# Attention context in four column strips of the array: values stationary, denominators by a second matmul, context turned by TensorE

**Profiler page.** The page is one execution under the profiler, slowest core; times in us unless marked ns, Lnnn a source line. Parts: engine busy times, 40 slices in busy tenths (PEclk is TensorE's granted clock), DMA queues, the critical chain, the costliest instruction groups (busy, mean ns, idle before and its releaser), DMA issues.

```text
span 119.1 us, 2199 instructions; the slowest of 8 cores (117.3 to 119.1 us)
## 1 busy us (share of the span) xinstructions
PE 111.1 (93%) x827; PEld 103.8 (87%) x827; DVE 62.3 (52%) x181; ACT 53.1 (45%) x98; POOL 40.7 (34%) x80
## 2 busy tenths in 40 slices
PE   4958999999997999999999999999999998999991
PEld 3737879999987988889899999899999998899990
DVE  3318385249941397986813088766223915823311
ACT  7636285987187503473943222547522252024200
POOL 6524939219779990623500003500000152000000
PEclk9996799999999999999999999999999999999999
DMA  3999978200021144200100024411010000110011
GB/s 92 172 287 362 229 156 240 116 0 3 11 55 40 37 97 102 66 0 6 44 0 0 6 55 100 110 43 44 0 50 0 0 0 24 29 44 0 0 44 44
DMA packets 5964, 8.06 MB, mean 68 GB/s; under 512 B 1055, under 2 KB 4512, under 8 KB 5826
## 3 DMA queue, kind: packets, MB, share of 16 engines
q1 hardware_dynamic: 5954, 7.93, 25.0%
HBM read 4.91 MB, written 1.05 MB: 50 GB/s over the span
## 4 chain that ended last, share of the span: by engine, by line
PE 64%; DVE 15%; ACT 6%; DMA 6%; issue 3%; POOL 2%; SPq 1%; ACTq 0%; POOLq 0%; DVEq 0%
DMA bt<-maskT 6%; PE fb L823 5%; PE fb L796 5%; PE fb L825 5%; PE fb L824 5%; PE fb L797 5%; PE fb L798 5%; PE sc L747 4%; PE sc L736 3%; PE fb L805 3%; PE mx L632 2%; PE sc L657 2%; PE sc L659 2%; DVE sc L1010 2%; PE mx L633 2%
## 5 line engine op out<-in xcount | busy, mean ns | idle before, releaser
L1075 DVE SCALAR_TENSOR_TENSOR hl<-fb,hh 128x512 fp32r<-128x512 f32 x16 | 11.0, 686 | 16.2 <-ACT hh L523 16.2
L823 PE MATMUL fb<-wo,hh 128*128 128x256 f32 x64 | 18.7, 292 | 0.4 <-DVE hl L1075 0.4
L523 ACT ACTIVATE hh<-fb 128x512 fp32r<-128x512 f32 x16 | 9.5, 596 | 20.6 <-PE fb L805 20.6
L796 PE MATMUL fb<-x1h,wi 128*128 128x256 f32 x64 | 18.5, 288 | 0.0
L825 PE MATMUL fb<-wo,hl 128*128 128x256 f32 x64 | 18.0, 281 | 0.0
L824 PE MATMUL fb<-wo,hh 128*128 128x256 f32 x64 | 18.0, 281 | 0.0
L797 PE MATMUL fb<-x1l,wi 128*128 128x256 f32 x64 | 18.0, 281 | 0.0
L798 PE MATMUL fb<-x1h,wi 128*128 128x256 f32 x64 | 17.9, 280 | 0.0
L343 POOL TENSOR_TENSOR ve<-mv,eps 128x2 f32<-128x2 f32 x3 | 0.6, 200 | 36.5 <-DVE mv L1038 36.5
L823 PEld LDWEIGHTS fb<-wo,hh 128*128 128x128 f32 x64 | 12.0, 188 | 0.8 <-DVE hl L1075 0.6
L824 PEld LDWEIGHTS fb<-wo,hh 128*128 128x128 f32 x64 | 12.1, 189 | 0.1
(11 more groups left out here) (146 smaller groups left out, 272.1 us busy)
## 6 DMA issues: line engine op xcount, KB each, us to landing
xt<-x SPq DMA_DIRECT2D x4, 256.0 KB, 8.5
wi_raw<-wiT SPq DMA_DIRECT2D x2, 512.0 KB, 8.7
wo_raw<-woT SPq DMA_DIRECT2D x1, 1024.0 KB, 14.8
qs<-qh SPq DMA_DIRECT2D x16, 64.0 KB, 2.0
y<-x SPq DMA_DIRECT2D x8, 128.0 KB, 1.7
qs<-ql SPq DMA_DIRECT2D x8, 64.0 KB, 2.0
lb_raw<-lowT SPq DMA_DIRECT2D x1, 392.0 KB
kb_raw<-kbundle SPq DMA_DIRECT2D x1, 384.0 KB, 6.9
```

Source lines behind the costliest of these rows:

```text
L523: act.activation(hh[:, 2 * i:2 * i + 2, :], pairs_of(fb[i]), ACT.Relu).then_inc(hh_done.sem, 1)
L796: pe.matmul(out, wi[:, 0, k, c], x1h[:, f % 2, k, :], start=k == 0, stop=False)
L823: pe.matmul(o, hh[:, i, c], wo[:, i, 0, :], start=i == 0, stop=False)
L1075: dve.scalar_tensor_tensor(hl[:, 2 * i:2 * i + 2, :], pairs_of(fb[i]), 0.0, hh[:, 2 * i:2 * i + 2, :].bitcast(F32), ALU.max, ALU.subtract) ...
```

**Old kernel.**

| what | value |
|---|---|
| time, median of 3 runs | 120.18 us (119.81 to 120.36) |
| time of the profiled execution | 120.83 us |
| its span on the slowest core (core 1) | 119.1 us; the other cores 117.3 to 118.1 us |
| granted TensorE clock, mean | 0.985 on core 1, 0.997 to 1.000 on the others |
| busy: PE / PE weight load | 111.1 us (93%) / 103.8 us (87%) |
| busy: DVE / ACT / POOL | 62.3 us (52%) / 53.1 us (45%) / 40.7 us (34%) |
| share of the chain that ended last | PE 64%, DVE 15%, ACT 6%, DMA 6%, issue 3% |

**Reference program.**

```python
# x: (16, 512, 256), ctx_1024: (16, 64, 256), mask (16, 512, 64), all float32; 16 heads of 16
def attention(hq, hk, mask, Wq, bq, Wk, bk, Wv, bv):
    q, k, v = split_heads(hq @ Wq.T + bq), split_heads(hk @ Wk.T + bk), split_heads(hk @ Wv.T + bv)
    scores = einsum("bhqd,bhkd->bhqk", q / sqrt(16), k) + ((1.0 - mask) * -10000.0)[:, None]
    return merge_heads(einsum("bhqk,bhkd->bhqd", softmax(scores), v))

def ffn(x):                       # 8 experts of rank 4, the top one per token
    top1 = argmax(x @ gate_W.T + gate_b)
    base = x @ wi_W.T + wi_b      # 256 -> 1024
    inter = relu(base + (x @ lora_A[top1].T) @ lora_B[top1].T)
    return inter @ wo_W.T + wo_b  # 1024 -> 256

x = x + tanh(g_xattn[0]) * attention(layernorm(x), ctx_1024, mask, ...)
x = x + tanh(g_ffn[0]) * ffn(layernorm(x))
```

**Change tried.** The operands of the value step change places. The values of a pair of heads (128 keys x 32 columns, float32) are stationary and pT (128 keys x 256 tokens) is moving, so that a matmul writes 32 partitions; the four pairs of a half (g) go to partitions 0, 32, 64 and 96 of bank sc[0]. A second set of matmuls with the same moving operand and a stationary matrix of ones and zeros (sums) writes the denominators, each repeated for the 16 features of its head, to bank sc[1]. Per part there are 16 float32 matmuls of 256 moving columns where there were 16 of 34. VectorE takes the reciprocal of all of sc[1] (128x512) and multiplies it with sc[0] into cT; TensorE transposes cT back in four 128x128 blocks into sc[1]; VectorE adds x from there. The order of the steps on TensorE, ScalarE and VectorE is changed around these. The diff:

```diff
@@ -49,7 +49,6 @@
 STK = MROW + H
 LLOW = ER + 1
 LK = TERMS * ER + 2
-VW = HD + 1
 GW = E + ER
 
 C_BK, C_BQ, C_TG, C_G, C_GB = 0, KT, 2 * KT, 2 * KT + 2, 2 * KT + 2 + KT * GW
@@ -108,7 +107,8 @@
         kml = sb("kml", [P, NB, KT, HT, SK], F32R)
         kbd = sb("kbd", [P, NP, 2, SK], F32R)
         hot = sb("hot", [P, H, SK], F32R)
-        vv = sb("vv", [P, NB, NP, 2, VW])
+        vv = sb("vv", [P, NB, NP, 2, HD])
+        sums = sb("sums", [P, 2, HD])
 
 
         ident = sb("ident", [P, P])
@@ -135,7 +135,8 @@
 
         nm = sb("nm", [P, U, NT, H])
         pT = sb("pT", [P, 2, NP, T])
-        rs = sb("rs", [P, U, NT, H])
+        rs = sb("rs", [P, KT * T])
+        cT = sb("cT", [P, KT * T])
 
 
         st1, mv1 = sb("st1", [P, U, NT, 6]), sb("mv1", [P, U, NT, 2])
@@ -172,8 +173,8 @@
         y_out = sem("y_out")
 
 
-        const_done, clear_done, ones_done, ident_done, one_hot = (
-            sem(n) for n in ("const_done", "clear_done", "ones_done", "ident_done", "one_hot"))
+        const_done, clear_done, sums_clear, ones_done, ident_done, one_hot = (
+            sem(n) for n in ("const_done", "clear_done", "sums_clear", "ones_done", "ident_done", "one_hot"))
         both_done, vone_done = sem("both_done"), sem("vone_done")
         bt_done, bT_hi, bT_done = sem("bt_done"), sem("bT_hi"), sem("bT_done")
         tanh_done, wob_done, gA_hi, gA_done = (sem(n) for n in ("tanh_done", "wob_done", "gA_hi", "gA_done"))
@@ -194,7 +195,7 @@
         smax_full, smax_done = Events(sem("smax_full"), 2 * NT), Events(sem("smax_done"), 2 * NT)
         mT_full, mT_done = Events(sem("mT_full")), Events(sem("mT_done"), NQ)
         sT_full, pT_done = Events(sem("sT_full"), NQ), Events(sem("pT_done"), NQ)
-        pv_full, rs_done, on_done, x1_done = (Events(sem(n), NT) for n in ("pv_full", "rs_done", "on_done", "x1_done"))
+        pv_full, rs_done, cT_done, cx_full, x1_done = (Events(sem(n)) for n in ("pv_full", "rs_done", "cT_done", "cx_full", "x1_done"))
         stat2, aggr2, x1b_done = (Events(sem(n), NT) for n in ("stat2", "aggr2", "x1b_done"))
         var2, rstd2, shift2 = Events(sem("var2"), 2, first=1), Events(sem("rstd2"), first=1), Events(sem("shift2"), first=1)
         first_var, first_rstd, first_shift = (sem(n) for n in ("first_var", "first_rstd", "first_shift"))
@@ -373,6 +374,7 @@
             pool.memset(hot[:, :, :].bitcast(F32), 0.0).then_inc(clear_done, 1)
             pool.memset(mr[:, :, :].bitcast(F32), 0.0).then_inc(clear_done, 1)
             pool.memset(vv[:, :, :, :, :], 0.0).then_inc(clear_done, 1)
+            pool.memset(sums[:, :, :], 0.0).then_inc(sums_clear, 1)
             pool.memset(uc[:, :, :].bitcast(F32), 0.0).then_inc(clear_done, 1)
             pool.memset(gb_b[:, :], 0.0).then_inc(clear_done, 1)
             pool.wait_ge(const_done, 8)
@@ -433,7 +435,7 @@
                 for b in range(NB):
                     for h in range(2):
                         src = v_ps[b * SK:(b + 1) * SK, :].rearrange("p (j h d) -> p j h d", j=NP, h=2)[:, :, h, :]
-                        act.activation(vv[h * SK:(h + 1) * SK, b, :, h, 0:HD], src, ACT.Copy,
+                        act.activation(vv[h * SK:(h + 1) * SK, b, :, h, :], src, ACT.Copy,
                                        scale=tg[b * SK:(b + 1) * SK, 0:1]).then_inc(v_done, 1)
 
             def gate_weight_high():
@@ -542,14 +544,14 @@
             split_queries(1)
             wi_high(1)
             bias_high(1, later_cols)
-            split_x(2)
             gate_weight_high()
             lowrank_weight()
+            split_x(2)
+            normalize_x1(0, 0)
+            normalize_x1(0, 1)
             first_rows(1)
             wo_high(0)
-            normalize_x1(0, 0)
             probabilities(1, 0)
-            normalize_x1(0, 1)
             probabilities(1, 1, 2, 3)
             split_x1(0)
             split_queries(2)
@@ -641,7 +643,7 @@
                         if u == 0:
                             pe.wait_ge(kl_done, KT)
                         elif u > 1:
-                            x1_done.wait(pe, u - 1, i)
+                            x1_done.wait(pe, u - 1)
                     elif u > 1:
                         smax_done.wait(pe, u, i - 2)
                     if u == 1:
@@ -721,32 +723,31 @@
                                          qs[0:STK, j, :], start=False, stop=j % 2 == 1)
                     last.then_inc(sT_full.sem, 1)
 
-            def first_values(a, t, *banks):
-                for i in banks:
-                    if i == 0 and t == 0:
-                        if a == 0:
-                            pe.wait_ge(vone_done, 2)
-                            smax_done.wait(pe, 0)
-                    if i == 0 and a > 0:
-                        x1_done.wait(pe, a - 1, t)
-                    if t == 0:
-                        pT_done.wait(pe, a, i)
-                    for j in (2 * i, 2 * i + 1):
-                        v = vv[:, 0, j, :, :].rearrange("p h v -> p (h v)")
-                        last = pe.matmul(sc[t][:, j * 2 * VW:(j + 1) * 2 * VW], pT[:, a % 2, j, t * P:(t + 1) * P], v, start=True, stop=True)
-                    if i == NQ - 1:
-                        last.then_inc(pv_full.sem, 1)
-
-            def values(a, i):
-                if i == 0:
-                    pT_done.wait(pe, a)
-                pT_done.wait(pe, a, i)
-                for t in range(NT):
-                    for j in (2 * i, 2 * i + 1):
-                        v = vv[:, by_batch(a), j, :, :].rearrange("p h v -> p (h v)")
-                        last = pe.matmul(sc[t][:, j * 2 * VW:(j + 1) * 2 * VW], pT[:, a % 2, j, t * P:(t + 1) * P], v, start=True, stop=True)
-                    if i == NQ - 1:
-                        last.then_inc(pv_full.sem, 1)
+            def values(a, g):
+                if g == 0:
+                    if a == 0:
+                        pe.wait_ge(vone_done, 2)
+                        pe.wait_ge(v_done, 2 * NB)
+                        smax_done.wait(pe, 0)
+                    x1_done.wait(pe, a - 1)
+                    if a >= PARTS:
+                        pT_done.wait(pe, a)
+                pT_done.wait(pe, a, 2 * g + 1)
+                for out, at_once in ((sc[0], None), (sc[1], sums[:, :, :])):
+                    for r in range(PT):
+                        j = g * PT + r
+                        v = vv[:, by_batch(a), j, :, :] if at_once is None else at_once
+                        last = pe.matmul(out[r * PR:(r + 1) * PR, g * T:(g + 1) * T], v.rearrange("p h d -> p (h d)"), pT[:, a % 2, j, :],
+                                         start=True, stop=True)
+                if g == KT - 1:
+                    last.then_inc(pv_full.sem, 1)
+
+            def turn_context(a):
+                cT_done.wait(pe, a)
+                for t in range(NT):
+                    for g in range(KT):
+                        last = pe.transpose(sc[1][:, t * D + g * P:t * D + (g + 1) * P], cT[:, g * T + t * P:g * T + (t + 1) * P], ident[:, :])
+                last.then_inc(cx_full.sem, 1)
 
             def turn_x1(a):
                 if a == 0:
@@ -850,34 +851,33 @@
             first_scores(0, 3)
             first_maxima(0, 2, 3)
             queries(1, 0, 1)
-            first_values(0, 0, 0, 1, 2, 3)
-            scores_for_max(1, 0, 1)
+            values(0, 0)
+            values(0, 1)
+            scores_for_max(1, 0, 1, 2, 3)
+            turn_context(0)
             turn_x(2)
-            scores_for_max(1, 2, 3)
-            first_values(0, 1, 0, 1, 2, 3)
             first_scores(1, 0, 1)
             turn_max(1)
             first_scores(1, 2, 3)
             first_maxima(1, 0, 1, 2, 3)
-            first_values(1, 0, 0, 1)
             turn_x1(0)
-            queries(2, 0)
-            first_values(1, 0, 2, 3)
-            queries(2, 1)
-            first_values(1, 1, 0, 1)
+            values(1, 0)
+            queries(2, 0, 1)
+            values(1, 1)
             gate(0, 0)
             gate(0, 1)
-            for i in range(0, FT, 2):
+            hidden_base(0, 0)
+            turn_context(1)
+            for i in range(2, FT, 2):
                 hidden_base(0, i)
             turn_lowrank(0)
-            first_values(1, 1, 2, 3)
             first_hidden(0)
             scores_for_max(2, 0)
             first_hidden(1)
             scores_for_max(2, 1)
             first_hidden(2)
+            turn_x1(1)
             scores_for_max(2, 2)
-            turn_x1(1)
             first_hidden(3)
             scores_for_max(2, 3)
             output(0, 0, quarter(0))
@@ -897,14 +897,13 @@
             output(0, 1, quarter(3))
             hidden(1, 0)
             values(2, 0)
+            queries(3, 0, 1)
             values(2, 1)
-            queries(3, 0, 1)
             hidden(1, 1)
-            values(2, 2)
-            values(2, 3)
             hidden(1, 2)
             hidden(1, 3)
             output(1, 0, quarter(0))
+            turn_context(2)
```

(63 more changed lines are left out.)

**Forecast.** TensorE, busy for 93% of the span, was taken to bound the kernel. Value step and turn at 4.1 us for 3.42 us, 0.7 us more in each of four parts, added 2.7 us: 122.9 us, range 116.0 to 125.8 us.

**Effect.** Run time went up by 13.6%.

| what | before | after |
|---|---|---|
| time, median of 3 runs | 120.18 us (119.81 to 120.36) | 136.3 us (135.78 to 137.39) |
| ratio to before | | 1.136, 95% interval 1.1245 to 1.1481 |
| time of the profiled execution | 120.83 us | 135.78 us |
| its span on the slowest core | 119.1 us (core 1) | 134.0 us (core 5) |
| granted clock, by core | 0.985 to 1.000 | 0.936 to 0.974 |

The kernel became 16.1 us slower. The prediction was 122.9 us, with 116.0 to 125.8 us as its range.

A forecast was written before the change was run, and what follows sets the result against it.

The forecast's parts named there:

- VectorE's reciprocal grows from 16 columns, 0.17 us, to 512, but ... VectorE is half idle: VectorE, each part: wider reciprocal, but two multiplications and two additions become one of each; no time was added.
- the prediction's whole sum: TensorE's value step and turn back: 4.1 us for 3.42 us, 0.7 us more in each of four parts, 2.7 us.
- The sum's 4.1 us a part: TensorE, each part: 16 float32 matmuls over 256 columns plus four transposes take 4.1 us, where 3.42 us was taken before.
- the 0.215 us of the prediction: TensorE: one instruction of a float32 matmul over 256 moving columns, from the values projection's four instructions in 0.86 us.
- The prediction's own way to four strips at once: TensorE's value step: 16 matmuls in four rounds, 1.72 us, 2.2 us with the turn; saves 1.2 us a part, about 116 us.
- The rival without any overlap: TensorE's value step: strips do not overlap, 6.9 us and the turn cost 3.9 us a part, about 136 us; no own chance.
- The turn back: TensorE, after the value step: four added transposes per part, priced by four such instructions that took 0.44 us.
- The places where TensorE goes into strips and out of them: TensorE, around the value matmuls: may cost what is in flight, 0.16 us in at most 16 places, up to 2.6 us more.

**Why the prediction was wrong: the reciprocal of the repeated denominators.**

**The main cause.** The change writes every denominator 16 times, so that VectorE takes the reciprocal of 128x512 elements per part where it took two of 128x16. One such reciprocal takes 3.35 us, and it stands between the value matmuls and the transposes that turn the context back. TensorE waits in front of these for the normalized context: 10.6 us in four waits, with a granted clock of 0.50 to 0.53 in 10.9 us behind three of them on the slowest core. With the reciprocal replaced by a copy of the same size (0.68 us), the time fell from 136.3 to 125.7 us, with half of its columns replaced to 129.6 us, and with such a reciprocal of x added to the kernel before, and nothing else, it rose from 120.5 to 138.7 us.

**The step that failed: "VectorE's reciprocal grows from 16 columns, 0.17 us, to 512, but ... VectorE is half idle".** It gave the wide reciprocal no price, so that the sum has nothing for it, and no place: it has no term for TensorE waiting for it. A price could be had from the trace of the kernel before, and the place from the diff. Its timeline of VectorE (start us, us), and a group of its page, have

```profile
92.54 0.25 DVE L1008 RECIPROCAL rs<-sc 128x16 f32<-128x16 f32 x1
92.82 0.43 DVE L1010 TENSOR_TENSOR sc<-sc,rs 128x256 f32<-128x256 f32 x1
...
L1075 DVE SCALAR_TENSOR_TENSOR hl<-fb,hh 128x512 fp32r<-128x512 f32 x16 | 11.0, 686 | 16.2 <-ACT hh L523 16.2
```

The last two, 0.43 us for 256 columns and 0.69 us for 512, give 1.0 ns a column and 0.17 us to start with, so the 0.25 us of the reciprocal leave 0.08 us for 16 columns, 4.9 ns a column, and an estimate of 2.7 us for 512. In four parts that is 10.8 us, where the prediction's whole sum added 2.7 us. The prediction's 0.17 us for the narrow one was read from the chain, where it is only what the reciprocal did not share with the operation before it. The runs give (3.35 - 1.75) / 256 = 6.25 ns a column, against (0.68 - 0.41) / 256 = 1.05 ns for a copy. So a column of the reciprocal cost six times one of a copy.

**"Half idle" is an average.** VectorE is busy for 54% of the span after the change (52% before), and still TensorE waits for it (10.6 us for cT), since the reciprocal is one piece of work between two steps of TensorE's own list, and the list has too little other work in between.

**The strips were mis-sized the other way.** The sum's 4.1 us a part leave about 3.7 us for the 16 matmuls beside the 0.44 us of the turn. This term was an estimate, and no run shows it: they take 1.86 to 2.0 us. Eight instructions start every 0.44 us; one after the other, at the 0.215 us of the prediction, eight would need 1.72 us, so that this is by estimate the pace of four at once. By the trace of the changed kernel four instructions of the values start together (at 96.75 us), though the program puts the second instruction of each matmul between them. Even with four instructions of the same strip in a row in the program the pace stayed the same, and the time too (125.8 against 125.7 us, both with the copy in place of the reciprocal). In that run the trace shows all eight instructions of the values (from 23.18 us) ahead of the eight of the sums (from 23.63 us), though the program alternates them (if its records have the engine's order). The prediction's own way to four strips at once was also added up too high: 3.42 - 2.16 = 1.26 us saved in each of four parts give about 115 us, and not 116.

**The rival without any overlap named 136 us, and the time was 136.3 us, but for another reason.** Nothing of that rival happened: the value matmuls got faster, by about 1.4 us a part. A time that fits is no proof of a cause.

**The turn back.** Four transposes take about 0.4 us of TensorE at a granted clock of 1.00 (from 105.95 to 106.36 us in the trace of the changed kernel), as predicted (0.44 us), and with that the exchange saves about 1.0 us a part on TensorE. What the sum left out is that the turn makes TensorE wait for its own result by way of VectorE. The places where TensorE goes into strips and out of them were also seen (from 96.54 to 98.84 us of that trace): the last instruction before them has 0.21 us to itself in place of 0.12, the first one after them starts about 0.1 us late and has 0.23 us, in all about 0.3 us a stretch. Only the 0.1 us of it that comes before the next instruction is in the 1.86 us of an undivided value step (1.72 us by the estimate for four at once); with the value step in two stretches it comes twice (2.0 us).

**What is still lost without the reciprocal.** With the copy the kernel still took 5.3 us more than before, though the strips save 3.9 us. TensorE's waits were 6.9 us longer than before. On cores with a granted clock of 1.000 the span was 121.4 us (median), where it was 117.7 us before: 3.7 us of the loss come without any lower clock. The slowest core was also granted 0.53 of the clock in 3.6 us near the end. Normalizing the context of the last part one step earlier in VectorE's list brought the cores at 1.000 to 119.9 us and the kernel to 124.1 us. Putting ScalarE's list back as it was brought no more that is clear of the noise (119.8 and 123.7 us). About 3 us stay, with waits of 1.8 us for hl (the low half of the hidden layer) and of 1.6 us for xl (the low half of x) that the list before did not have at that length; that they are its whole cause was not shown.

**What to carry to other kernels.**

Price an operation that grows by its cost per column, from two widths or from a cheap operation of a known width, and not by its busy share: a reciprocal cost six times a copy per column here, so denominators are better inverted while they are few, before they are repeated (a kernel that does so with the strips was not run). Float32 matmuls with 32 stationary columns in four strips ran at about four times the rate of those with 128 in both orders tried (0.11 us each against 0.43 us), but what comes out has the features on the partitions, and the way back goes through VectorE and TensorE again. Leave enough other work in TensorE's list over that way, as the waits were paid twice here on the slowest core, once as holes (10.6 us for cT) and once at a granted clock of 0.50 to 0.53 (10.9 us of work); with the same waits some cores paid the second time and others did not (0.53 on core 5 and 1.00 on core 0 from 83.3 to 86.9 us).

**What the runs showed of the hardware.**

- VectorE's reciprocal in float32: 0.25 us for 16 columns, 1.75 us for 256, 3.35 us for 512, from PSUM, and also 3.35 us from SBUF; a copy from PSUM 0.41 us for 256 and 0.68 us for 512.
- Float32 matmuls with 32 stationary and 256 moving columns, in four strips: 0.11 us each at a granted clock of 1.00, against 0.43 us for one with 128 stationary columns. That this is due to four strips in parallel is how the four equal starts (at 96.75 us in the changed kernel) are read; all matmuls in one strip were not tried.
- By the trace, the instructions of the strips did not start in program order: four of the values started together at 96.75 us in the changed kernel, where two of each strip stand in a row in the program, and at 23.2 us in the run with four of each strip in a row; there all eight of the values came ahead of the eight of the sums. That the records have another order than the engine is not ruled out.
- On core 5 of the changed kernel, after waits of 3.15 us, of 1.4 us (with 0.8 us more soon after it) and of 3.75 us TensorE was granted 0.50 to 0.53 of its clock for stretches of 3.3 to 4 us while it was busy all the time, and 0.50 with the wide reciprocal in the kernel before for 10 us without a break. Its first wait of 2.4 us had no such stretch behind it (1.00 from 29.5 to 31.5 us), but the same wait on core 0 had (0.50), and there the one of 1.4 us had none (1.00 from 83.3 to 86.9 us). With the copy, after the same waits of 1.1 and 1.9 us, core 5 had 3.6 us at 0.53 and core 0 none (1.000 over its span). What decides this between cores was not found.
